# Scan products in a common pool of eight PSUM banks, a three-block decay tile, and weight preparation on three engines

### What does this kernel compute?

```python
def _L0_attn_ref(x, ...):                      # one of two layers, each x = x + layernorm(layer(layernorm(x)))
    xm = resid_mix_m[0] * x + resid_mix_m[1] * x0
    vg = rms_norm(xm) @ in_proj_w
    ...                                        # causal conv of 4 taps and silu on value
    Bm = (xm @ B_proj_w).reshape(Bb, L, HS, NS)
    Cm = (xm @ C_proj_w).reshape(Bb, L, HS, NS)
    dt = jax.nn.softplus(dt_bias)
    y = selective_scan(value, -jnp.exp(A_log), Bm, Cm, dt, CHUNK) + D_param * value
    xm = xm + mamba_scale * (y * silu(gate) @ out_proj_w)
    xm = xm + m_mlp_scale * mlp(rms_norm(xm), m_fc_w, m_proj_w)
    ...                                        # causal attention, 16 query heads on 4 key heads, then an mlp

def _L0_ffn_ref(x, ...):                       # the other layer, width 512
    h = silu(w1 x * w1_s) * (w2 x * w2_s)
    h = gelu(h1 h * h1_s)
    h = gelu(h2 h * h2_s)
    return w3 h * w3_s
```

### Which lines change?

The fixed pair CB is gone. All eight banks rotate, and each head's scan product has one of them. One item of TensorE now makes the products of four heads (two pairs), and their multiplication by the decay is two items of VectorE, one for each pair. LM has three blocks a head, the first one twice, so that one VectorE instruction for one head covers 384 columns; before, one instruction covered 512 columns of two heads and a second 256. The triangle is cut by GpSimd, and the factor dt moves from LM into the weights of C. High parts of the weights are made by ScalarE, low parts and row scales by VectorE and GpSimd. To make room, the input buffer has two slots for three, the attention output half of its size, and the transposed inputs of the second MLP and of the feed-forward layer share one buffer, with waits that keep them apart. The strings TURNS and BANKS are new throughout and are left out here. A dictionary FILL of padding matmuls is added and is empty.

```diff
-XBUF = 3
+XBUF = 2
...
 def _scan():
 
     items = [("bc", 0), ("bc", 1)]
-    for n in range(SCORES):
-        items += [("sc", n)]
-        if n + 2 < SCORES:
-            items += [("bc", n + 2)]
-        if n % 2 == 0 and n > 0:
-            items += [("va", n // 2 - 1)]
-        if n == 4:
-            items += [("yg", 0)]
+    for k in range(BATCHES):
+        items += [("sc", k), ("mask", 2 * k)]
+        if k == 2:
+            items += [("va", 1), ("yg", 0)]
+        items += [("mask", 2 * k + 1)]
+        if k + 1 < BATCHES:
+            items += [("bc", 2 * k + 2), ("bc", 2 * k + 3)]
+        if k in (1, 3):
+            items += [("va", k - 1)]
     return items + [("va", BATCHES - 1), ("yg", 1)]
...
-    weights_in = [("w_heads", 0), ("w_first", 0), ("w_split", 0), ("w_split", 1), ("w_decay", 0), ("w_mix", 0), ("w_back", 0), ("w_ffn", 0)]
+    weights_in = [("w_heads", 0), ("w_first", 0), ("w_scale", 0)] + several("w_split", 2) + several("w_decay", BATCHES) + [("w_mix", 0), ("w_back", 0), ("w_ffn", 0)]
...
-    attention = [("v_in", 0), ("k_turn", 0)] + several("q2_turn", TILES) + piece(0) + piece(1) + [("pv", 0)] + piece(2) + [("pv", 1)]
-    attention += several("y_rows", 2)
+    attention = [("v_in", 0), ("k_turn", 0)] + several("q2_turn", TILES) + piece(0) + piece(1) + [("pv", 0)] + piece(2)
+    attention += [("y_rows", 0), ("pv", 1), ("y_rows", 1)]
...
-        xm_turn=["M", M_XM], n_turn=["M", M_N], gates=["M", M_G + k], val_turn=["M", M_XT], bc=["S", k],
+        xm_turn=["M", M_XM], n_turn=["M", M_N], gates=["M", M_G + k], val_turn=["M", M_XT], bc=["S", k], sc=["C"] + [4 * k + h for h in range(4)],
...
-    sl = sb("sl", [P, 2, 512])
-    diff, causal = sl[:, 0, 0:2 * P], sl[:, 1, 0:2 * P]
+    sl = sb("sl", [P, 512])
+    diff = sl[:, 0:3 * P]
...
-    LM = sb("LM", [P, HS, 2, P])
+    LM = sb("LM", [P, HS, 3, P])
...
-    bnT_hi, bnT_lo = sb("bnT_hi", [P, TOK], F32R), sb("bnT_lo", [P, TOK], F32R)
+    xT_hi, xT_lo = sb("xT_hi", [P, TOK], F32R), sb("xT_lo", [P, TOK], F32R)
...
-    bank = [ctx.enter_context(nc.psum_tensor(f"bank{k}", [P, 512], F32)) for k in range(6)]
-    CB = ctx.enter_context(nc.psum_tensor("CB", [P, 2, 512], F32))
+    bank = [ctx.enter_context(nc.psum_tensor(f"bank{k}", [P, 512], F32)) for k in range(8)]
...
+        elif c0 == "C":
+            engine.wait_ge(S["masked"], at(i0, "masked", n0 // 2 + 1))
...
-    mixer_w = [(causal, t["c_causal"]), (w_B, t["w_B"]), (w_C, t["w_C"]), (rows[:, 1:3, :], t["rows"][:, 2:4, :]),
+    mixer_w = [(w_B, t["w_B"]), (w_C, t["w_C"]), (rows[:, 1:3, :], t["rows"][:, 2:4, :]),
...
+        def w_decay(i, k):
+            pool.wait_ge(lm_exp, k + 1)
+            four = LM[:, 4 * k:4 * k + 4, 0:2, :]
+            g.affine_select(four, four, [[0, 4], [0, 2], [1, P]], ALU.is_ge, zero, base=0, channel_multiplier=-1).then_inc(lm_ready, 1)
+
+        def by_row(w, r, nk):
+            g.tensor_tensor(w[:], w[:], r.unsqueeze(1).to_broadcast([P, nk, D]), ALU.mult)
+
+        def w_mix(i, _):
+            pool.wait_ge(mixer_in, 16 * len(mixer_w))
+            by_row(w_out, rows_m[:, R_MS, :], 2)
+            by_row(w_mpj, rows_m[:, R_MM, :], NBLK)
+            pool.wait_ge(mix_half, 1)
+            g.tensor_tensor(w_mfc_lo[:], w_mfc, w_mfc_hi[:].bitcast(F32), ALU.subtract).then_inc(mix_ready, 1)
+
+        def w_back(i, _):
+            pool.wait_ge(back_in, 16 * len(back_w))
+            by_row(w_apj, rows_b[:, R_AM, :], NBLK)
+            by_row(w_3, rows_b[:, R_W3, :], NBLK)
+            g.tensor_tensor(w_o[:], w_o[:], rows_b[:, R_AS, :], ALU.mult)
+            pool.wait_ge(back_half, 1)
+            g.tensor_tensor(w_afc_lo[:], w_afc, w_afc_hi[:].bitcast(F32), ALU.subtract).then_inc(back_ready, 1)
...
-            act.wait_ge(prep, 1)
-            a.activation(sc[:, 1, :], sc[:, 0, :], ACT.Exp).then_inc(prep_act, 1)
-            a.activation(sc[:, 2, :], sc[:, 11, :], ACT.Exp).then_inc(prep_act, 1)
-
-        def w_decay(i, _):
-
-            act.wait_ge(decay_in, 16 * len(decay_w))
-            act.wait_ge(prep, 2)
-            for h in range(HS):
-                a.activation(LM[:, h, :, :].rearrange("p a q -> p (a q)"), diff, ACT.Exp, scale=sc[:, 3, h:h + 1]).then_inc(prep_act, 1)
+            act.wait_ge(heads_dve, 1)
+            a.activation(sc[:, 1, :], sc[:, 0, :], ACT.Exp).then_inc(heads_act, 1)
+            a.activation(sc[:, 2, :], sc[:, 11, :], ACT.Exp).then_inc(heads_act, 1)
+
+        def w_first(i, _):
+            act.wait_ge(first_in, 16 * len(first_w))
+            a.activation(w_in_hi[:], w_in, ACT.Copy).then_inc(w_in_half, 1)
+
+        def w_split(i, m):
+            if m == 0:
+                act.wait_ge(mixer_in, 16 * len(mixer_w))
+            if m == 1:
+                act.wait_ge(bc_scaled, 1)
+            w, hi = ((w_B, w_B_hi), (w_C, w_C_hi))[m]
+            a.activation(hi[:], w, ACT.Copy).then_inc(bc_half, 1)
+
+        def w_mix(i, _):
+            a.activation(w_mfc_hi[:], w_mfc, ACT.Copy).then_inc(mix_half, 1)
+
+        def w_back(i, _):
+            act.wait_ge(back_in, 16 * len(back_w))
+            a.activation(w_afc_hi[:], w_afc, ACT.Copy).then_inc(back_half, 1)
+
+        def w_ffn(i, _):
+            act.wait_ge(ffn_in, 16 * len(ffn_w))
+            for w, hi, _lo in ffn_split:
+                last = a.activation(hi[:], w, ACT.Copy)
+            last.then_inc(ffn_hi, 1)
+
+        def w_decay(i, k):
+
+            if k == 0:
+                act.wait_ge(heads_dve, 2)
+            for h in range(4 * k, 4 * k + 4):
+                last = a.activation(LM[:, h, :, :].rearrange("p a q -> p (a q)"), diff, ACT.Exp, scale=sc[:, 3, h:h + 1])
+            last.then_inc(lm_exp, 1)
...
-            if i > 0:
-                wait_full(act, "A", i - 1, A_YT + n)
+            if n > 0:
+                wait_full(act, "A", i, A_YT + n - 1)
+            elif i > 0:
+                wait_full(act, "A", i - 1, A_YT + 1)
             act.wait_ge(S["pv"], at(i, "pv", n + 1))
-            a.activation(yv[:, n, :], psum("PV", i, n), ACT.Copy).then_inc(S["pv_evac"], 1)
+            a.activation(yv[:], psum("PV", i, n), ACT.Copy).then_inc(S["pv_evac"], 1)
...
         def n4_turn(i, _):
-            hi_part("T", i, T_N4, bnT_hi[:], "n4_hi")
+            if i > 0:
+                wait_full(act, "F", i - 1, F_W + NBLK - 1)
...
         def x2_turn(i, _):
-            hi_part("F", i, F_X2, x2T_hi[:], "x2_hi")
+            wait_full(act, "T", i, T_FC + 1)
+            hi_part("F", i, F_X2, xT_hi[:], "x2_hi")
...
-            dve.wait_ge(first_in, 16 * len(first_w))
-            prep_link(v.tensor_copy(w_in_hi[:], w_in))
-            v.tensor_tensor(w_in_lo[:], w_in, w_in_hi[:].bitcast(F32), ALU.subtract).then_inc(prep, 1)
+            dve.wait_ge(w_in_half, 1)
+            v.tensor_tensor(w_in_lo[:], w_in, w_in_hi[:].bitcast(F32), ALU.subtract).then_inc(w_in_ready, 1)
+
+        def w_scale(i, _):
+            dve.wait_ge(mixer_in, 16 * len(mixer_w))
+            by_head = w_C.rearrange("p (h n) -> p h n", n=NS)
+            v.tensor_tensor(by_head, by_head, sc[:, 10, :].unsqueeze(2).to_broadcast([P, HS, NS]), ALU.mult).then_inc(bc_scaled, 1)
 
         def w_split(i, m):
-            if m == 0:
-                dve.wait_ge(mixer_in, 16 * len(mixer_w))
             w, hi, lo = ((w_B, w_B_hi, w_B_lo), (w_C, w_C_hi, w_C_lo))[m]
-            prep_link(v.tensor_copy(hi[:], w))
-            last = v.tensor_tensor(lo[:], w, hi[:].bitcast(F32), ALU.subtract)
-            if m == 1:
-                last.then_inc(prep, 1)
-
-        def w_mix(i, _):
-            prep_link(v.tensor_copy(w_mfc_hi[:], w_mfc))
-            v.tensor_tensor(w_mfc_lo[:], w_mfc, w_mfc_hi[:].bitcast(F32), ALU.subtract)
-
-            for w, r, nk in ((w_out, R_MS, 2), (w_mpj, R_MM, NBLK)):
-                for k in range(nk):
-                    last = v.tensor_tensor(w[:, k, :], w[:, k, :], rows_m[:, r, :], ALU.mult)
-            last.then_inc(prep, 1)
-
-        def w_decay(i, _):
-            dve.wait_ge(prep_act, 2 + HS)
-
-            for h in range(HS):
-                one = LM[:, h, :, :].rearrange("p a q -> p (a q)")
-                last = v.scalar_tensor_tensor(one, one, sc[:, 10, h:h + 1], causal, ALU.mult, ALU.mult)
-            last.then_inc(prep, 1)
+            dve.wait_ge(bc_half, m + 1)
+            v.tensor_tensor(lo[:], w, hi[:].bitcast(F32), ALU.subtract).then_inc(bc_ready, 1)
...
-            prep_link(v.tensor_copy(w_afc_hi[:], w_afc))
-            v.tensor_tensor(w_afc_lo[:], w_afc, w_afc_hi[:].bitcast(F32), ALU.subtract)
-            for w, r, nk in ((w_apj, R_AM, NBLK), (w_3, R_W3, NBLK)):
-                for k in range(nk):
-                    v.tensor_tensor(w[:, k, :], w[:, k, :], rows_b[:, r, :], ALU.mult)
-            v.tensor_tensor(w_o[:], w_o[:], rows_b[:, R_AS, :], ALU.mult)
...
-        def w_ffn(i, _):
-            dve.wait_ge(ffn_in, 16 * len(ffn_w))
-            for w, hi, _lo in ffn_split:
```

(158 more changed lines are left out.)

85 lines of the change are left out of this document (18 added, 67 removed).

### What does the profiler show before the change?

The page is one execution under the profiler, slowest core; times in us unless marked ns, Lnnn a source line. Parts: engine busy times, 40 slices in busy tenths (PEclk is TensorE's granted clock), DMA queues, the critical chain, the costliest instruction groups (busy, mean ns, idle before and its releaser), DMA issues.

```text
span 1056.4 us, 23989 instructions
## 1 busy us (share of the span) xinstructions
PE 925.2 (88%) x9056; PEld 775.6 (73%) x9056; DVE 741.0 (70%) x2125; ACT 669.9 (63%) x1525; POOL 380.7 (36%) x614
## 2 busy tenths in 40 slices
PE   1678799999999999999999999999999999868766
PEld 1566567787878878887878788788778787847566
DVE  4965968786968687777878686777778685664330
ACT  4233466867677685857676776859686767454641
POOL 2252124334343343333343343333433434333431
PEclk9898779999999999999999999999999999879898
DMA  8000000000000000000000000000000000000000
GB/s 273 1 1 7 6 2 6 7 6 12 7 11 7 11 2 16 1 7 11 7 11 7 11 2 17 1 12 6 7 11 7 7 7 7 2 11 2 11 6 6
DMA packets 17346, 14.50 MB, mean 14 GB/s; under 512 B 1872, under 2 KB 15696, under 8 KB 16976
## 3 DMA queue, kind: packets, MB, share of 16 engines
q1 hardware_dynamic: 17232, 12.96, 3.9%
HBM read 10.86 MB, written 2.10 MB: 12 GB/s over the span
## 4 chain that ended last, share of the span: by engine, by line
PE 53%; ACT 23%; DVE 14%; issue 6%; POOL 4%; DMA 0%; ACTq 0%; POOLq 0%; SPq 0%; DVEq 0%
PE bank L1185 41%; PE CB L1185 7%; DVE cv L951 4%; ACT junk L596 3%; ACT P L753 2%; ACT h L781 2%; PE bank L1196 2%; ACT L781 2%; DVE M L963 2%; ACT L668 1%; ACT sl L759 1%; PE bank L1389 1%; ACT BC L603 1%; ACT hD_hi L643 1%; ACT h L787 1%
## 5 line engine op out<-in xcount | busy, mean ns | idle before, releaser
L1185 PE MATMUL bank<-hD_hi,w_h_hi 128*128 128x256 f32 x512 | 149.1, 291 | 10.9 <-POOL hD_lo L571 6.7
L526 POOL TENSOR_SCALAR_AFFINE_SELECT P<-P 128x256 f32<-128x256 f32 (+1 forms) x192 | 92.7, 498 | 176.1 <-ACT P L753 171.7
L1185 PE MATMUL bank<-hD_lo,w_h_hi 128*128 128x256 f32 x512 | 146.4, 286 | 0.0
L1185 PE MATMUL bank<-hD_hi,w_h_lo 128*128 128x256 f32 x512 | 146.4, 286 | 0.0
L1185 PE MATMUL CB<-BC 64*128 64x256 f32 (+1 forms) x1024 | 121.9, 357 | 11.0 <-DVE M L964 8.6
L603 ACT ACTIVATE BC<-bank 128x512 f32<-128x512 f32 x128 | 77.9, 609 | 84.2 <-PE bank L1185 83.5
L963 DVE TENSOR_TENSOR M<-CB,LM 128x512 f32<-128x512 f32 x128 | 87.9, 687 | 59.2 <-PE CB L1185 57.8
L1092 DVE TENSOR_REDUCE mneg<-bank 128x2 f32<-128x512 f32 (+1 forms) x192 | 118.5, 679 | 6.4 <-PE bank L1185 6.4
L1185 PEld LDWEIGHTS CB<-BC 64*128 64x128 f32 x1024 | 91.5, 191 | 38.3 <-issue 17.1
L753 ACT ACTIVATE P<-bank 128x512 f32<-128x512 f32 x192 | 102.3, 603 | 25.0 <-PE bank L1185 23.9
L787 ACT ACTIVATE h<-bank,cols 128x256 f32<-128x256 f32 x128 | 53.8, 471 | 92.3 <-PE bank L1185 92.0
(11 more groups left out here) (254 smaller groups left out, 2595.1 us busy)
## 6 DMA issues: line engine op xcount, KB each, us to landing
xh<-in_x SPq DMA_DIRECT2D x16, 128.0 KB, 2.1
P<-in_w_h SPq DMA_DIRECT2D x2, 1024.0 KB, 8.8
x_res<-in_x SPq DMA_DIRECT2D x16, 128.0 KB, 2.1
out<-out_sb SPq DMA_DIRECT2D x16, 128.0 KB, 1.8
M<-in_w_B SPq DMA_DIRECT2D x1, 512.0 KB, 5.0
M<-in_w_C SPq DMA_DIRECT2D x1, 512.0 KB, 5.2
Qs<-in_w SPq DMA_DIRECT2D x2, 256.0 KB, 5.1
M<-in_w_in SPq DMA_DIRECT2D x1, 256.0 KB, 2.7
```

Source lines behind the costliest of these rows:

```text
L526: g.affine_select(p3, p3, [[0, parts], [1, P]], ALU.is_ge, zero, base=0, channel_multiplier=-1).then_inc(S["pmask"], 1)
L1185: return p.matmul(o, lhsT, rhs, start=start, stop=True, skip_group_check=True)
```

### How long did it take before?

| | |
|---|---|
| time, median of 3 runs | 1058.11 us (1050.71 to 1058.16) |
| profiled execution: time, span | 1058.08 us, 1056.4 us |
| mean granted TensorE clock | 0.959 |
| TensorE matmuls busy | 925.2 us, 88% |
| VectorE busy | 741.0 us, 70% |
| ScalarE busy | 669.9 us, 63% |
| GpSimd busy | 380.7 us, 36% |
| chain that ended last | TensorE 53%, ScalarE 23%, VectorE 14%, issue 6%, GpSimd 4% |

### What did the forecast say?

The prediction took TensorE as the bound through most of the run and VectorE in the start. From 1058 us it took 12 us for the start and 8 us for the steady stretch: 1038 us, range 1010 to 1062 us.

### What happened to the run time?

The edit saved 3.1% of the run time.

The kernel became faster: 1020.94 us (median of 4 runs, 1017.77 to 1025.79) beside 1054.41 us for the kernel before on the same occasion; the ratio is 0.9691, with a 95% interval of 0.9623 to 0.9760. Timed a second time it was 1024.38 us beside 1052.97 us, a ratio of 0.9725 (0.9666 to 0.9783). So the gain is 29 to 33 us.

The account below looks back on a forecast made before the run.

Parts of the forecast that it names:

- The bound: From 160 to 900 us: TensorE's unchanged matmuls are busy 700.04 of 740 us, so at best 40 us of gaps can be won.
- The steady gain of 8 us: Steady stretch: the pool removes at most 8.6 us of TensorE's waits for VectorE; freer order adds, shared buffers take back; net 8 us.
- The start, 12 us: Start, where VectorE limits: decay multiplication (6.42 us) and casts leave VectorE, last C weight split comes earlier; gain 12 us.
- No change at the end: End of the kernel: the change was expected to make no difference there.
- The strongest case against the change: 64 scan items each hold four banks, other chains run short: 0.7 us idle each, 45 us, 1091 us; over 1% slower: 0.10.

### Why the kernel became faster, and why the prediction was right in its range and wrong in its reason

**The main cause.** TensorE bounds the kernel, and the change makes its matmuls cheaper by putting the scan products of four heads, which use half of the array, in one unbroken row. So these products stand in 64 rows in the run where they stood in 128, and TensorE goes over to half of the array and away from it half as often for them. With a full-array matmul set between the two pairs of heads, the changed kernel took 1060.58 us; with a half-array matmul in the same place it took 1031.32 us; without either, 1024.38 us; the kernel before took 1052.97 us beside them. So cutting the rows by a passage to the full array and back costs 29.3 us, as much as the whole change gained. Taking the half-array matmul's 6.9 us as the cost of the added matmul itself, the changed kernel with its rows cut in two stands at 1060.58 - 6.9 = 1053.7 us: all other parts of the change gave about nothing in sum.

That sum hides two things. Over the whole order the part of the array that TensorE uses changes 551 times in the kernel before, 467 times in the changed kernel and 595 times with the rows cut. The cut put in 128 changes for 29.3 us, 0.23 us each; at that price the 84 changes fewer of the whole change are worth 19 us. This is an estimate, as only changes between half and full array were priced. The cut kernel has 44 changes more than the kernel before, 10 us by the same price, and something else in the change must win about as much back. Of that, the new preparation gave 4.3 us when it was put alone into the kernel before (1049.91 us beside 1054.73). The rest was not traced.

**The bound.** The prediction said that from 160 to 900 us TensorE sets the pace, at 700.04 of 740 us busy. Right. It went on that at best the 40 us of gaps could be won, as the matmuls themselves are not changed. This is the step that failed. The 9056 matmuls stayed, but their busy time went from 925.2 to 898.2 us, while TensorE's idle time went only from 131.2 to 125.9 us. Over five units of the steady stretch TensorE stood idle for 15.0 us before and 15.8 us after, and yet a unit takes 57.0 us where it took 58.2. How long a matmul holds TensorE depends on its neighbour in the order: 0.23 us behind a row on half the array, 0.12 us behind one of its own kind.

**The steady gain of 8 us.** It was sized from 8.6 us in which TensorE waited for VectorE to free the fixed pair of banks. That wait did go, to 0.2 us, but TensorE's idle time ahead of the scan products did not shrink: it was 11.0 us before and 13.0 after, as waits for ScalarE took its place (its copies of B and C ended 2.2 us of it before and 8.6 us after). The pace gives 1.2 us a unit, which would be 19 us over 16 units, and it came from the cheaper matmuls. The pool of eight banks as such gave no gain that the runs show: with the pool kept and only the rows cut in two, the gain was gone. What the pool does is make room for the row of four heads, since four products take four banks at once.

**The start, 12 us.** The prediction put this down mainly to preparation work taken off VectorE. The sum that ends unit 0's scan part came 11.0 us earlier (78.9 us instead of 89.9), so the size was right at that point. Where it counts it was smaller: TensorE's idle time in the first 160 us fell by 5.1 us, from 49.0 to 43.9. The new preparation alone, put into the kernel before, brought unit 0's sum forward by 5.7 us and the kernel's time down by 4.3 us. With ScalarE's casts of the feed-forward weights 22 us later (63.3 instead of 41.7 us) the same preparation made the kernel slower, 1063.45 us beside 1052.97. So the preparation is about half of the earlier sum; the new order and the wider decay tile share the other half in a way that no run separates.

**No change at the end.** The prediction put this term at nothing. The stretch behind the last unit's sum at the end of its scan part grew from 138.8 to 167.7 us, as the new order runs the scan ahead and leaves more of the other chains for the end. That takes back 28.9 of the 61.2 us by which this sum came earlier.

**The strongest case against the change** was 45 us of idle time, since each scan item needs four free banks and other chains could run short. It did not come. Of the 13.0 us ahead of the scan products most is ended by ScalarE's copies and not by VectorE's freeing of banks, and all of TensorE's idle time together fell.

**The sum.** 1038 us was forecast and 1020.94 measured: the direction and the range held, with 20 us forecast and 33 us measured. That the range held is luck in part. The 20 us were to come from shorter waits, and those gave 5.3 us; the other 27.0 us came from matmuls that take less time, which stood in no term.

### What carries over to other kernels?

Where TensorE is the bound, read its timeline for changes in the part of the array that matmuls use ("64*128" beside "128*128"), and set work on equal parts side by side; here the passage from half the array to the full one and back cost 0.41 us. Count the changes over the whole order and not for one group alone: here a new order that saved them at the scan products added some elsewhere. An unchanged count of matmuls doesn't mean an unchanged busy time. Preparation moved off a crowded engine must be placed in the new engine's order as carefully as any other item: a few casts placed 22 us late turned a gain of 4 us into a loss of 10 us.
